# Self-attention with values beside 64 columns of ones, and its output projection in the same block

## The edit

The 64 feature columns of a head lie beside 64 columns of ones, in alternating halves, so the product with the probabilities has outputs in 64 rows and the sums, repeated, in the other 64. VectorE divides there by a reciprocal over 64 x 512 elements; outputs stay by feature rows and are split in that form by ScalarE and VectorE. The output projection is done at the end of the same block, by chunks of 128 features, with its weights split during heads 3 to 10. Four of the eight tiles of the value projection move to the start of the attention block. The row of maxima is negated by a factor of -1 in the products instead of by an operation, and the ring of PSUM banks has two entries instead of three. The first load no longer waits for the row of ones.

```diff
 def self_projections(...):
-    VOUT = ROWS * SH * SD // BANK
+    VOUT = ROWS * SH * SD // BANK // 2
...
-def self_attention(nc, g, ins, scr, v, out, early):
+def self_attention(nc, g, ins, scr, v, x_hi, x_lo, wv_hi, wv_lo, outs_hi, outs_lo, w_hi, w_lo, raw, bias, early):
-    BANKS = 3
-    PER = QB + 2
+    PER = QB + 1
+    O, R = 4, 6
+    VOUT, VFIRST = ROWS * SH * SD // BANK, 4
+    Y = [6, 7, 0, 1]
+    WFIRST = 3
-                    v=([P, BUFS, QB, VW], F32), v_hi=([P, BUFS, QB, VW], F32R), v_lo=([P, BUFS, QB, VW], F32R),
+                    v_hi=([P, BUFS, QB, P], F32R), v_lo=([P, BUFS, QB, P], F32R),
...
 # SyncE
+            load(0)
+            sp.wait_ge(s["ones"], 1)
+            load(1)
+            load(2)
+            fetch(sp, s["early"], early)
...
 # GpSimd: memsets of 1.0 and 0.0 beside the values, then for each head
+                low_part(n)
+                if n + 2 < SH:
+                    values_lo(n + 2)
...
 # TensorE
+            def ring_bank(entry):
+                if entry >= 2:
+                    pe.wait_ge(s["ring_out"], entry - 1)
+                return g["ps"][:, R + entry % 2, :]
-            def turn_output(n, entry, slot):
-                pe.wait_ge(s["out_read"], n + 2)
...
-                        last = nc.tensor.matmul(g["ps"][0:VW, O, :], vp[:, buf, 2 * t + c, :],
+                        last = nc.tensor.matmul(g["ps"][:, O + n % 2, :], vp[:, n % BUFS, 2 * t + c, :],
...
+            def project_outputs(t, chunks):
+                for k in chunks:
+                    for i, (part, weights) in enumerate(((outs_hi, w_hi), (outs_lo, w_hi), (outs_hi, w_lo))):
+                        last = nc.tensor.matmul(g["ps"][:, Y[t], :], part[:, k, t * P:(t + 1) * P], weights[:, k, :],
+                                                start=(k == 0 and i == 0), stop=(k == KW - 1 and i == 2))
...
+            for n in range(VFIRST, VOUT - 1):
+                project_values(n)
+            for qb in range(QB):
+                max_product(0, qb)
+            project_values(VOUT - 1)
+            turn_maxima(0)
+            for n in range(SH):
+                scores(n, 0)
+                if n + 1 < SH:
+                    for qb in range(QB - 1):
+                        max_product(n + 1, qb)
+                if n > 0:
+                    values(n - 1, 0)
+                if n + 1 < SH:
+                    max_product(n + 1, QB - 1)
+                scores(n, 1)
+                if n + 1 < SH:
+                    turn_maxima(n + 1)
+                if n > 0:
+                    values(n - 1, 1)
+            pe.wait_ge(s["w_lo"], KW)
+            pe.wait_ge(s["o_lo"], SH - 4)
+            pe.wait_ge(s["row"], SH)
+            for t in (0, 1):
+                project_outputs(t, range(0, KW - 2))
             for t in range(NG):
+                values(SH - 1, t)
+            pe.wait_ge(s["p"], SH * NG)
+            for t in (2, 3):
+                project_outputs(t, range(0, KW - 2))
+            pe.wait_ge(s["o_lo"], SH - 2)
+            for t in range(ROWS):
+                project_outputs(t, [KW - 2])
+            pe.wait_ge(s["o_lo"], SH)
+            for t in range(ROWS):
+                project_outputs(t, [KW - 1])
...
 # ScalarE, for each head
+                exps(n, 0)
+                if n >= 2:
+                    outputs_hi(n - 2)
+                exps(n, 1)
+                if n + 2 < SH:
+                    values_hi(n + 2)
+                if WFIRST <= n < WFIRST + KW:
+                    act.wait_ge(s["early"], 16 * len(early))
+                    nc.scalar.copy(w_hi[:, n - WFIRST], raw(n - WFIRST)).then_inc(s["w_hi"], 1)
...
 # VectorE
-            def finish_maxima(entry):
-                dve.wait_ge(s["ring_out"], entry)
-                nc.vector.tensor_scalar(m["row"][:], m["mx"][:], -1.0, None, ALU.mult).then_inc(s["maxed"], 1)
-            def read_output(n):
-            def write_output(n, entry, slot):
...
+            def outputs(n):
+                at = outputs_at(n)
                 dve.wait_ge(s["pv"], (n + 1) * NG)
+                if n > 0:
+                    dve.wait_ge(s["o"], n)
+                nc.vector.reciprocal(m["rec"][at], g["ps"][sums_at(n), O + n % 2, :]).then_inc(s["inv"], 1)
                 dve.wait_ge(s["inv"], n + 1)
+                if n > 3:
+                    dve.wait_ge(s["o_lo"], n - 3)
+                nc.vector.tensor_tensor(m["o"][at, n // 2 % 2, :], g["ps"][at, O + n % 2, :], m["rec"][at], ALU.mult).then_inc(s["o"], 1)
+            def outputs_lo(n):
+                at = outputs_at(n)
+                dve.wait_ge(s["o_hi"], n + 1)
+                nc.vector.tensor_tensor(outs_lo[at, n // 2, :], m["o"][at, n // 2 % 2, :], outs_hi[at, n // 2, :].bitcast(F32),
+                                        ALU.subtract).then_inc(s["o_lo"], 1)
...
+            for n in range(SH):
+                if n >= 2:
+                    outputs(n - 2)
+                if n + 1 < SH:
                     for qb in range(QB):
+                        read_max(n + 1, qb)
+                    read_row(n + 1)
+                low_part(n)
+                if n >= 2:
+                    outputs_lo(n - 2)
+                if WFIRST <= n < WFIRST + KW:
+                    dve.wait_ge(s["w_hi"], n - WFIRST + 1)
+                    nc.vector.tensor_tensor(w_lo[:, n - WFIRST], raw(n - WFIRST), w_hi[:, n - WFIRST].bitcast(F32), ALU.subtract
+                                            ).then_inc(s["w_lo"], 1)
...
 def perceiver_kernel(...):
-            output_projection(nc, g, "s", lambda t: rows[:, t].rearrange("p h d -> p (h d)"), SH * SD, w_out, o["bias"])
...
```

More of the change, by code:

```diff
@@ L919, in _ @@
                     for k in range(KT):
-                        wk = weights[:, i % 2, k]
+                        wk = weights[i % 2][:, k]
                         if i < 2:
@@ L938, in _ @@
                     act.wait_ge(s["w"], 16 * i + 16)
-                    nc.scalar.copy(w_hi[:, 1 - i, k], w[:, k]).then_inc(s["whi"], 1)
+                    nc.scalar.copy(w_hi[1 - i][:, k], w[:, k]).then_inc(s["whi"], 1)
                 act.wait_ge(s["prod"], o + 1)
@@ L946, in _ @@
         def _(dve):
-            nc.vector.memset(v[:, :, :, SD:], 1.0)
             for o in range(2 * OUTS):
@@ L973, in self_attention @@
     NG = S // (2 * P)
     BUFS = 4
-    BANKS = 3
-    VW = SD + 1
     SCALE = float(SD) ** -0.5
-    PER = QB + 2
+    PER = QB + 1
+    O, R = 4, 6
+    KW = SH * SD // P
+    VOUT, VFIRST = ROWS * SH * SD // BANK, 4
+    Y = [6, 7, 0, 1]
+    WFIRST = 3
     with ExitStack() as ctx:
-        s = semaphores(nc, ctx, "sa", "early ones head_v scored p low_dve low_pool pv ring_in ring_out maxed row out_read inv in0 in1 in2 in3")
+        s = semaphores(nc, ctx, "sa", "early ones vprod vread head_hi head_lo scored p low_dve low_pool pv ring_in ring_out row inv o o_hi o_lo "
+                       "w_hi w_lo biased prod added stats in0 in1 in2 in3")
@@ L990, in _, with load @@
         @block.sync
         def _(sp):
-            def load(n, buf):
+            def load(n):
                 q, k = (t.rearrange("s b (h r) c -> s b h r c", h=SH) for t in (scr["sq"], scr["sk"]))
[L994 to L997, removed]
@@ L999, in step @@
-            def step(n, turn, buf):
-                if past(n):
-                    sp.wait_ge(s["scored"], n * NG)
[L1002 to L1009, removed]
+                buf = n % BUFS
+                for dst, row, src in ((m["q1"], 0, q[0]), (m["q1"], SD, q[0]), (m["k1"], 0, k[0]), (m["k1"], SD, k[1]),
+                                      (m["q2"], 0, q[1]), (m["k2"], 0, k[0])):
+                    sp.dma_start(words(dst[row:row + SD, buf]), src[0, n]).then_inc(landed[buf], 16)
@@ L1011, in _, with low_part @@
+            load(0)
[3 more added lines that the diff above has]
+            fetch(sp, s["early"], early)
+            for n in range(SH - 3):
+                if n > 0:
+                    sp.wait_ge(s["scored"], n * NG)
+                load(n + 3)
+            sp.wait_ge(s["early"], 16 * len(early))
         @block.gpsimd
         def _(pool):
-            v_of = v.rearrange("p (b q) h c -> p b h q c", b=NB)
-            def low_part(n, par):
+            def low_part(n):
@@ L1032, in step @@
[L1032 to L1049, removed]
+                nc.gpsimd.tensor_tensor(m["lo"][:, n % 2 * NG + 1, :], m["full"][:, 1, :],
+                                        m["hi"][:, n % 2 * NG + 1, :].bitcast(F32), ALU.subtract).then_inc(s["low_pool"], 1)
@@ new lines, in values_lo @@
+            def values_lo(n):
+                pool.wait_ge(s["head_hi"], n + 1)
+                nc.gpsimd.tensor_tensor(m["v_lo"][:, n % BUFS, :, outputs_at(n)], v[:, :, n],
+                                        m["v_hi"][:, n % BUFS, :, outputs_at(n)].bitcast(F32), ALU.subtract).then_inc(s["head_lo"], 1)
+            for buf in range(BUFS):
```

(198 more changed lines are left out.)

73 lines of the change are left out of this document (23 added, 50 removed).

## The computation

```python
def attn(x, Wq, Wk, Wv, Wo, bo):            # b=2, s=512, d=512, H=16, DH=64, float32
    q, k, v = ((x @ W).reshape(b, s, H, DH) for W in (Wq, Wk, Wv))
    scores = jnp.einsum('bqhd,bkhd->bhqk', q, k) * DH ** -0.5
    out = jnp.einsum('bhqk,bkhd->bqhd', jax.nn.softmax(scores, axis=-1), v).reshape(b, s, H * DH)
    return out @ Wo + bo

x = x + xattn(layernorm(x), ctx, ...)       # 512 queries over 8192 keys
x = x + attn(layernorm(x), ...)             # the change is here
x = x + ffn(layernorm(x), ...)              # 8 experts
```

## Where the time went without the edit

| | |
|---|---|
| time, median of 3 runs | 1912.91 us (1897.79 to 1971.93) |
| profiled execution | 1895.74 us, span of the slowest core 1894.0 us |
| PE busy | 1721.4 us (91%) |
| DVE busy | 1190.3 us (63%) |
| ACT busy | 978.8 us (52%) |
| POOL busy | 837.4 us (44%) |

### One profiled run, no edit

The page is one execution under the profiler, slowest core; times in us unless marked ns, Lnnn a source line. Parts: engine busy times, 40 slices in busy tenths (PEclk is TensorE's granted clock), DMA queues, the critical chain, the costliest instruction groups (busy, mean ns, idle before and its releaser), DMA issues. The chain is left out here.

```text
span 1894.0 us, 24636 instructions; the slowest of 8 cores (1880.4 to 1894.0 us)
## 1 busy us (share of the span) xinstructions
PE 1721.4 (91%) x9270; PEld 1018.3 (54%) x9270; DVE 1190.3 (63%) x1286; ACT 978.8 (52%) x1565; POOL 837.4 (44%) x398
## 2 busy tenths in 40 slices
PE   4999879999999999999999999996979983599999
PEld 2788667774333333333333333334856763378887
DVE  4576624444777677777777777725437745677776
ACT  2234223334666666666666666673315531266675
POOL 0000000004989988999999999971016611000000
PEclk9999989999999999999999999998989996699999
DMA  5699987557654445454544445311733405069995
GB/s 168 224 282 293 301 199 215 178 167 173 140 111 92 94 104 122 105 122 105 122 105 97 96 102 123 86 42 45 259 92 104 131 1 200 6 208 333 337 332 196
DMA packets 171098, 294.15 MB, mean 155 GB/s; under 512 B 14114, under 2 KB 92578, under 8 KB 157602
## 3 DMA queue, kind: packets, MB, share of 16 engines
q1 hardware_dynamic: 170980, 292.58, 54.9%
HBM read 231.37 MB, written 61.16 MB: 154 GB/s over the span
## 5 line engine op out<-in xcount | busy, mean ns | idle before, releaser
L697 DVE CUSTOM_DVE_ANT_0 ps<-ps,xa_bias 128x2048 f32<-128x2048 f32 x256 | 588.7, 2300 | 280.8 <-PE ps L515 280.8
L685 POOL TENSOR_TENSOR xa_sums<-xa_p,xa_sums 128x1024 f32<-128x1024 f32 x294 | 699.0, 2378 | 77.0 <-ACT xa_p L664 40.7
L664 ACT ACTIVATE xa_p<-ps 128x512 f32<-128x512 f32 x1024 | 543.4, 598 | 265.3 <-PE ps L558 261.1
L574 PE MATMUL ps<-xa_p,xa_v 128*32 128x512 f32 x2048 | 377.3, 612 | 0.0
L576 PE MATMUL ps<-xa_p,xa_ones 128*32 128x512 f32 x704 | 372.9, 612 | 0.0
L558 PE MATMUL ps<-xa_q,xa_k 98*128 98x512 f32 x1024 | 347.9, 439 | 1.0 <-ACT xa_q L634 0.7
L558 PEld LDWEIGHTS ps<-xa_q,xa_k 98*128 98x128 f32 x1024 | 167.8, 189 | 266.3 <-ACT xa_p L664 221.3
L685 POOL TENSOR_TENSOR xa_sums<-xa_p 128x1024 f32<-128x1024 f32 x16 | 38.2, 2386 | 451.2 <-ACT xa_p L664 451.1
L515 PE MATMUL ps<-xa_km,xa_qm 32*128 32x512 f32 x1024 | 130.4, 498 | 23.5 <-DVE xa_mx L697 23.5
L595 PE MATMUL ps<-w_wv_hi,xa_k 128*128 128x512 f32 x512 | 132.8, 402 | 20.0 <-DVE xa_k L714 20.0
L1489 DVE TENSOR_TENSOR ex_w_lo<-m_parts,ex_w_hi 128x2048 fp32r<-128x2048 f32 x64 | 146.0, 2282 | 2.2 <-ACT ex_w_hi L1462 2.2
(11 more groups left out here) (201 smaller groups left out, 2309.0 us busy)
## 6 DMA issues: line engine op xcount, KB each, us to landing
m_parts<-in_w_gate_up SPq DMA_DIRECT2D x64, 1024.0 KB, 7.6
xa_k<-scr_k SPq DMA_DIRECT2D x192, 256.0 KB
c_raw<-in_ctx SPq DMA_DIRECT2D x32, 1024.0 KB, 11.7
xa_km<-scr_k SPq DMA_DIRECT2D x64, 256.0 KB, 5.8
scr_v<-xa_p SPq DMA_DIRECT2D x16, 1024.0 KB, 5.7
xa_v<-scr_v SPq DMA_DIRECT2D x32, 512.0 KB, 8.7
scr_k<-proj_khi SPq DMA_DIRECT2D x15, 1024.0 KB, 10.0
scr_k<-proj_klo SPq DMA_DIRECT2D x15, 1024.0 KB, 13.0
```

What stands on the lines that cost most here:

```text
L574: nc.tensor.matmul(g["ps"][j * XD:(j + 1) * XD, O, :], m["v"][:, n % 2, tile, :], weights(n, tile), start=(group == 0), stop=(tile + 3 >= ...
L664: nc.scalar.activation(m["p"][:, pair % RING, tile % 2 * BANK:(tile % 2 + 1) * BANK], g["ps"][:, SCORES + slot_of["score", n, tile] % SBAN ...
L685: nc.gpsimd.tensor_tensor(mine, m["p"][:, pair % RING, :], mine if i > 1 else m["p"][:, (n * PAIRS + on_pool[n][0]) % RING, :], ALU.add).t ...
L697: nc.vector.tensor_tensor_reduce(out=products, in0=products, in1=m["bias"][:, c].rearrange("p r x -> p (r x)"), scale=1.0, scalar=-3.0e38, ...
```

## Expected

TensorE had set the pace of the heads; VectorE's longer loop would add some 45 us over 16 heads, against 10 and 25 us saved at start and output projection: about 10 to 15 us slower, 1913 us from about 1900, range 1862 to 1950.

## Timing with the edit

Change in run time: +4.6%.

The changed kernel takes 1985.4 us, the kernel before 1899.8 us (medians of 5 runs each): 1.046 times as long, 95% interval 1.040 to 1.052. The profiled executions differ by as much: spans of 1983.6 and 1894.0 us. In some executions of either kernel the cores of one die have a lower granted clock and longer spans, and in most runs of the experiments cores 0 to 3 had; the ratio leaves such executions out, and the experiments are compared by the median span of cores 4 to 7, over the executions in which those four were undisturbed.

A forecast was written before the change was run, and what follows sets the result against it.

The forecast's parts named there:

- the first half of the mechanism: In the middle heads TensorE, busy 104.90 of 107 us, loses 1.0 us a head of turning outputs, and VectorE gets the price.
- 10 to 11 us a head: VectorE's loop in a head: about 9 us of work plus the wait for the turned row, 2.5 to 3.5 us more than before.
- The reciprocal, forecast at 2.8 us: VectorE's reciprocal in each head, over 512 elements instead of 4: estimated at 2.8 us.
- 5 ns an element: Reciprocal's price on VectorE: four elements took 171 ns, 21 ns over a start of 150 ns, so 5 ns each.
- The subtraction for the outputs' low part, forecast at 0.68 us: New VectorE subtraction over 512 elements in each head, priced like the maximum over 512: about 0.68 us.
- the sum for the head: VectorE's work a head: some 1.6 us lost, multiply, subtraction and wide reciprocal gained; with the low part (1.23 us) about 9 us.
- The wait for TensorE, taken over from before at 1.2 us a head: VectorE's one real wait in its loop, until the maxima are turned into a row: 15.3 us over 13 heads, about 1.2 each.
- 10 us saved at the block's start: Half of the value projection fills the start of attention, where TensorE worked 12.52 of 24 us: 10 us saved.
- 25 us were forecast: Output projection: six of eight chunks done while VectorE finishes, about 17 of 42 us remain, 25 us saved.
- Wider values: TensorE's value products in the heads, 128 columns of weights and still 512 moving columns, should cost it nothing.
- The forecast's way to the other side: Reciprocal at one element per cycle (0.69 us) keeps heads near 7.7 us or below: 1863 us; faster by over 2% 0.17.

## Looking back

### Why the prediction was wrong

It forecast a small loss, 1913 us within 1862 to 1950; the kernel took 1985.4 us. The direction was right, and so was the first half of the mechanism: the pace of a head passes from TensorE to VectorE's in-order loop. The step that failed is the length of that loop: "10 to 11 us a head", some 45 us over 16 heads. It measured 17.1 us, where a head had taken 7.6 us before, and the heads took 124 us longer. The main cause of the loss is this loop, which now sets the pace and which before had been covered by TensorE. In one head followed through the trace, the 7 us beyond the forecast are 0.55 us of the reciprocal, 3.4 us of two subtractions and 3.2 us of waits for TensorE. Runs of the changed kernel with one thing altered price each (median spans of cores 4 to 7, where the change itself took 1977 us and the kernel before 1890 us):

- The reciprocal, forecast at 2.8 us, took 3.35 us. With a copy of the same elements in its place the kernel took 1932 us: 45 us, the largest single part of the loss, though the smallest part of the miss. The forecast's 5 ns an element came from a reciprocal of four elements that took 21 ns more than the assumed start of 150 ns; a start 10 ns shorter or longer would have given 4.1 or 1.6 us, so it was near by some luck. By the trace an element takes (3350 - 150) / 512 = 6.3 ns, against 1.05 ns in the other operations (512 elements in 689 ns, 1024 in 1226). The Trainium skill ("VectorE: DVE Perf Modes", "First, the fixed hardware budget") describes the reciprocal as an iterative division with a repeat count of 8.
- The subtraction for the outputs' low part, forecast at 0.68 us, took 2.7 to 2.9 us in nine of 16 heads, and that for the weights' low part, which the sum for the head left out, 1.1 to 1.2 us in seven of its eight heads. With both moved to where GpSimd is idle they took 0.67 us each and the kernel 1939 us: 38 us, of which a smaller part comes from filling a wait there (0.7 of 3.5 us a head). The forecast priced the subtraction by an operation that reads one operand, in PSUM; it reads two in SBUF, right behind an operation beside which GpSimd's subtraction runs. The subtraction ended 0.55 us after GpSimd's operation; where GpSimd began first, VectorE's low part took 3.37 instead of 1.22 us, and where VectorE began first, GpSimd's operation took 3.30 instead of 2.40 us. The kernel before already showed it: GpSimd's operation took 3.28 us there, while the copy out of PSUM that VectorE did beside it took the usual 0.69 us. The Trainium skill ("SBUF — State Buffer", "Who interferes with whom") states that a VectorE instruction with two SBUF inputs contends with a GpSimd instruction that reads SBUF, and that issue order decides who blocks. The trace agrees.
- The wait for TensorE, taken over from before at 1.2 us a head, was 4.4 us. The third product for the maxima waits 8 us for VectorE, and the fourth stands behind six products of the values. With TensorE idle these 8 us a head its granted clock was 0.70 over the middle heads, against 1.00 before: those six ran 0.43 us apart, at the 1.2 GHz level. With 28 needless products a head in the idle time the clock was 1.00, the waits 2.1 us and the kernel took 1957 us, 20 less. The forecast had no term for what TensorE's new idle time does to its own clock. The Trainium skill ("TensorE: Matmul & The Clock Gate", "What's actually happening") states that the default state is throttled and activity releases the throttle. The windows agree. With all values placed behind the maxima the kernel took 1958 us, 19 less: the wait for the fourth product went from 2.29 to 0, that for the turned row rose from 1.79 to 2.81 us.

One more part of the change bears on these waits, and no run tests it: the ring of PSUM banks for the maxima has two entries instead of three. By the code it is this that makes the third product wait for VectorE's first read; before, the first three ran without a wait. What a third entry would give back stays open.

Of the rest, 10 us saved at the block's start came near (10.5 measured, though no run parts the moved value projection from the load that no longer waits for the row of ones). For the output projection 25 us were forecast; 21.8 us measured from the last product of the values, and 15.6 us from the last score, since a third of its products moved ahead of those values. Wider values cost TensorE nothing at full clock: products 0.23 us apart with 128 columns of weights as with 65.

The forecast's way to the other side, a cheap reciprocal with 1863 us, would not have got there: with the copy alone the kernel still lost 42 us against the one before, and only with both subtractions moved as well was it level, 1890 us. The parts are not independent sums to the last microsecond: shortening VectorE's loop also gives clock back, 0.95 late in the heads with the copy and the moved subtractions together.

### What to carry to other kernels

When work goes from the engine that sets the pace to one that is already busy for three quarters of the time (78 of 107 us here), write down the second engine's whole loop in order, with the waits inside it, and ask what runs beside each operation and where its operands lie. Divide where there are few elements a partition (4 a head in rows, 512 here). If TensorE begins to idle in a loop, look at its granted clock there (0.70 with 8 us idle a head): products at the lower level can lengthen the very wait that made it idle.

### What the runs showed of the hardware

- Extra, useless products made the kernel faster: 28 a head raised the granted clock in the heads from 0.70 to 1.00 and took 20 us off.
- The reciprocal of 64 x 512 elements from PSUM took 3.35 us in all 16 heads, the copy 0.68 us.
- Beside GpSimd's subtraction, VectorE's subtractions with both operands in SBUF grew from 0.67 to 2.85 us and from 1.22 to 3.37 us; where VectorE began first, GpSimd's grew from 2.40 to 3.30 us.
